# Banded attention and FFN on eight cores: k laid out by feature by the host and split in place

**Profiler page.** The page is one execution under the profiler, slowest core; times in us unless marked ns, Lnnn a source line. Parts: engine busy times, 40 slices in busy tenths (PEclk is TensorE's granted clock), DMA queues, the critical chain, the costliest instruction groups (busy, mean ns, idle before and its releaser), DMA issues.

```text
span 73.8 us, 2668 instructions; the slowest of 8 cores (72.1 to 73.8 us)
## 1 busy us (share of the span) xinstructions
PE 62.7 (85%) x952; PEld 46.6 (63%) x952; DVE 45.6 (62%) x108; ACT 37.8 (51%) x87; POOL 33.4 (45%) x68
## 2 busy tenths in 40 slices
PE   0899979789769999998798899678998999999830
PEld 0899967466546666565464566365886878889500
DVE  0726979997926767676583505667483963468760
ACT  3405969564445655655505654477127284465600
POOL 4800055596989397979293850120007373300000
PEclk9999999999999999999999999999999999999998
DMA  0394000065043524544342500000000000002203
GB/s 0 66 369 134 0 0 9 0 111 116 0 47 68 77 39 24 91 31 84 22 85 27 88 0 0 0 0 0 9 0 0 0 0 0 4 9 71 71 24 118
DMA packets 2316, 3.31 MB, mean 45 GB/s; under 512 B 256, under 2 KB 1664, under 8 KB 2304
## 3 DMA queue, kind: packets, MB, share of 16 engines
q0 software_dynamic: 864, 1.18, 12.4%
q1 hardware_dynamic: 1440, 1.97, 9.1%
HBM read 3.80 MB, written 0.52 MB: 59 GB/s over the span
## 4 chain that ended last, share of the span: by engine, by line
PE 70%; issue 10%; DVE 9%; POOL 3%; ACT 3%; DVEq 0%; POOLq 0%; ACTq 0%
PE psum L765 14%; PE psum L785 10%; PE psum L704 7%; PE psum L778 6%; PE psum L739 5%; PE psum L680 4%; PE psum L588 4%; PE psum L628 3%; PE psum L684 2%; PE psum L609 2%; PE psum L622 2%; PE psum L655 2%; DVE neg L427 2%; PE psum L719 2%; PE psum L725 1%
## 5 line engine op out<-in xcount | busy, mean ns | idle before, releaser
L326 ACT ACTIVATE probs<-psum 128x384 f32<-128x384 f32 x32 | 13.9, 488 | 6.7 <-PE psum L684 6.5
L273 POOL TENSOR_SCALAR_AFFINE_SELECT probs<-probs 128x256 f32<-128x256 f32 (+2 forms) x32 | 14.2, 477 | 5.8 <-ACT probs L326 5.8
L785 PE MATMUL psum<-ident 128*128 128x128 f32 x40 | 7.9, 382 | 2.2 <-POOL ident L230 2.2
L431 DVE TENSOR_REDUCE neg<-psum 128x4 f32<-128x768 f32 x8 | 7.6, 955 | 3.0 <-PE psum L629 3.0
L785 PEld LDWEIGHTS psum<-ident 128*128 128x128 f32 x40 | 7.5, 292 | 2.2 <-issue 2.1
L296 POOL TENSOR_TENSOR hl<-hf,hh 128x256 f16<-128x256 f32 x6 | 4.0, 669 | 10.4 <-DVE var L459 7.4
L346 ACT ACTIVATE gs<-psum 128x256 f32<-128x256 f32 (+1 forms) x13 | 4.8, 367 | 7.2 <-PE psum L765 6.9
L477 DVE SCALAR_TENSOR_TENSOR hf<-psum,gs 128x256 f32<-128x256 f32 (+1 forms) x13 | 5.1, 402 | 4.2 <-ACT gs L346 4.1
L330 ACT ACTIVATE heads<-psum 128x256 f32<-128x256 f32 x8 | 3.1, 384 | 8.9 <-PE psum L704 8.9
L704 PE MATMUL psum<-probs,vals 128*32 128x192 f32 x128 | 6.7, 330 | 0.6 <-POOL probs L273 0.3
L778 PE MATMUL psum<-wdT,hh 128*128 128x256 f16 x24 | 5.9, 272 | 0.7 <-issue 0.3
(11 more groups left out here) (95 smaller groups left out, 148.8 us busy)
## 6 DMA issues: line engine op xcount, KB each, us to landing
X<-x SPq DMA_DIRECT2D x2, 256.0 KB, 4.3
ctxs<-ctx SPq DMA_DIRECT2D x2, 256.0 KB, 4.5
out<-yo SPq DMA_DIRECT2D x4, 128.0 KB, 1.9
wgT<-wg POOLq DMA_DIRECT2D x2, 192.0 KB, 3.6
wuT<-wu POOLq DMA_DIRECT2D x2, 192.0 KB, 3.5
wdT<-wd POOLq DMA_DIRECT2D x2, 192.0 KB, 3.5
wpT<-wp SPq DMA_DIRECT2D x1, 256.0 KB, 3.2
bias_all<-bias SPq DMA_DIRECT2D x1, 128.0 KB, 3.8
```

Of the source, the lines that this page charges most:

```text
L273: nc.gpsimd.affine_select(out=p, in_=p, compare_op=ALU.is_ge, fill=0.0, base=base, pattern=[[0, size], [step, n]], channel_multiplier=cm). ...
L326: nc.scalar.activation(probs[:, n], bank_st(n)[:, 0:2 * BAND], ACT.Exp, scale=DH ** -0.5).then_inc(s_P, 1)
L431: nc.vector.tensor_reduce(max_into(g, 1), psum[:, INNER:INNER + 2, 0:2 * BAND].rearrange("p c (j k) -> p c j k", j=2), AX_X, ALU.max, nega ...
L785: mm(psum[:, SUMS, 0:P], ident[:], ident[:], start=True, stop=True)
```

**Old kernel.**

| what | before |
|---|---|
| time, median of 3 (range) | 77.32 us (75.78 to 77.57) |
| profiled execution: its time, its span | 75.35 us, 73.8 us |
| spans of the 8 cores | 72.1 to 73.8 us |
| busy PE, DVE, ACT, POOL | 62.7, 45.6, 37.8, 33.4 us |
| exponentials (L326), 128x384, each | 488 ns |
| copy of a turned group (L420, DVE), 128x1024, each | 690 ns |
| masks (L273), 128x256, each | 477 ns |
| loads of X and ctx, 256 KB each, issue to landing | 4.3 and 4.5 us |
| DMA packets, bytes | 2316, 3.31 MB |

**Reference program.**

```python
x = x + xattn(layernorm(x), ctx, ctx, W_proj, b_proj)   # x, ctx: 16 x 256 x 256
x = x + ffn(layernorm(x), w_gate, w_up, w_down)

# xattn: 16 heads of 16 features, band of 64 keys to either side
scores = einsum('bhqd,bhkd->bhqk', qh, kh) * HEAD ** -0.5
scores = where(|q - k| > 64, -inf, scores)
y = einsum('bhqk,bhkd->bhqd', softmax(scores), vh) @ W_proj.T + b_proj
# ffn: silu(x @ wg.T) * (x @ wu.T) @ wd.T, hidden width 768, int weights / 127
```

**Modification.** The host lays out the context a second time, as `ctx_by_feature`: for each group 128 rows (2 heads x 4 slots x 16 features) by 2 x 256 columns in f32, every feature four times, 256 KB a group. The kernel loads it group by group. ScalarE writes `khigh`, the f16 of ctxT in the two slots where `is_low` is 1 and zero in the other two; one subtraction `ctxT - khigh` writes `kslots` in f16 (high, high, low, low), on VectorE for group 0 and on GpSimd for groups 1 to 7. Only q is still turned, `stack` is half as wide. Group 3 is turned in step 0 in place of step 1. The first layer norm takes the roots of batch 0 tile by tile. The start has 14 filler matmuls in place of 18, step 0 has 3 in place of 2. The loads of ctx in rows come after the first neg copy. GpSimd does the subtractions of groups 4 to 7 behind the masks of groups 0 to 3.

```diff
-FILL_START, FILL_STEP = 18, 2
+FILL_START, FILL_STEP = 14, 3
-        kparts = sb("kparts", [P, NT, HEADS, 3, DH], F16)
-        stack = sb("stack", [P, G, 2, 2, T], F16)
+        stack = sb("stack", [P, G, 2, T], F16)
+        ctxT = sb("ctxT", [P, G, 2, T], F32)
+        khigh = sb("khigh", [P, G, 2, T], F16)
+        kslots = sb("kslots", [P, G, 2, T], F16)
+        is_low = sb("is_low", [P, 1], F32)
...
         def k_of(g, c, j):
-            return stack[rows(c), g, 1, j]
+            return kslots[rows(c), g, j]
...
 # SyncE
-                for b in range(B):
-                    sp.dma_start(X[:, t, :], ...)
-                    sp.dma_start(ctxs[:, t, :], ...)
+                x_load(0)
+                k_load(0)
+                k_load(1)
+                x_load(1)
+                k_load(2)
+                k_load(3)
                 sp.wait_ge(s_nc, 1)
+                ctx_load(0)
+                sp.dma_start(bias[:], bias_in.partition_broadcast(P)).then_inc(ld_bias, 16)
+                k_load(4)
+                sp.wait_ge(s_nc, 2)
+                k_load(5)
+                ctx_load(1)
+                sp.wait_ge(s_nc, 3)
+                k_load(6)
+                k_load(7)
+                sp.wait_ge(s_nc, 4)
                 sp.dma_start(wpT[:], wp_in).then_inc(ld_wp, 16)
...
 # GpSimd
+                nc.gpsimd.memset(vals[:, :, :, DH:VW], 1.0).then_inc(s_ones_v, 1)
+                def k_slots(g):
+                    pool.wait_ge(s_kh, g + 1)
+                    nc.gpsimd.tensor_tensor(kslots[:, g], ctxT[:, g], khigh[:, g], ALU.subtract).then_inc(s_k, 1)
...
-                pool.wait_ge(s_ql0, QT)
-                nc.gpsimd.memset(vals[:, :, :, DH:VW], 1.0).then_inc(s_ones_v, 1)
+                k_slots(1)
                 pool.wait_ge(s_half, 1)
                 pool.wait_ge(s_va1, 1)
                 nc.gpsimd.tensor_tensor(rstd1[:, QT:NT], var1[:], neghalf[:], ALU.pow).then_inc(s_rs1, 1)
-                k_low(1)
+                k_slots(2)
                 for i in range(QT, NT):
                     ...
+                k_slots(3)
                 values(0)
-                values(1)
...
                 for g in range(G - 1):
                     mask(g, GROUP if g < G - 2 else 2)
+                    if g + NG < G:
+                        k_slots(g + NG)
+                    if g == 1:
+                        values(1)
                     if g < 6:
                         weights(g // 2, g % 2)
                     if g < 4:
                         ...
                         add_bias(g)
...
 # ScalarE
+                def k_high(g):
+                    if g == 0:
+                        act.wait_ge(s_low, 3)
+                    act.wait_ge(ld_k[g], 16)
+                    nc.scalar.activation(khigh[:, g], ctxT[:, g], ACT.Copy, scale=is_low[:]).then_inc(s_kh, 1)
+                def root(i):
+                    act.wait_ge(s_mv1, i + 1)
+                    nc.scalar.activation(std1[:, i:i + 1], mv1[:, i, 1:2], ACT.Sqrt, bias=eps[:]).then_inc(s_std1, 1)
...
-                root()
+                root(0)
+                root(1)
                 k_high(0)
                 q_high(0)
                 q_high(1)
+                k_high(1)
                 ...
                 stacking(1)
-                k_high(1)
+                k_high(2)
                 stacking(2)
+                k_high(3)
                 q_high(2)
                 q_high(3)
                 for g in range(G):
                     ...
                     exps(g, range(0, 2))
                     exps(g, range(2, GROUP))
+                    if 1 <= g and g + 3 < G:
+                        k_high(g + 3)
...
 # VectorE
                 stats(0)
+                variance(0, st1, mv1, s_st1, s_mv1)
                 stats(1)
-                variance(0, st1, mv1, s_st1, s_mv1)
-                dve.wait_ge(s_std1, 1)
-                nc.vector.reciprocal(rstd1[:, 0:QT], std1[:]).then_inc(s_rs1, 1)
+                variance(1, st1, mv1, s_st1, s_mv1)
                 norm1(0)
                 norm1(1)
-                k_low()
+                k0_slots()
...
 # TensorE, turn_parts(g)
-                    for s, parts in ((1, kparts), (0, qparts)):
-                        for q in range(QT):
-                            ...
+                    for q in range(QT):
+                        pe.wait_ge((s_ql0, s_ql1)[b], q + 1)
+                        for j in range(2):
+                            for c in range(2):
+                                ...
+                                for half in range(2):
+                                    r, t = c * ROWS + half * VW, j * T + q * P
+                                    last = nc.tensor.transpose(bank_turn(g)[r:r + VW, t:t + P], part, ident_h[:])
...
 # TensorE, scores(g)
+                    if g == 0:
+                        pe.wait_ge(s_k0, 1)
+                    else:
+                        pe.wait_ge(s_k, g)
...
                     if k == 0:
                         turn_parts(2)
+                        turn_parts(3)
                         warm_up(FILL_STEP)
                         neg_turn(0)
                         continue
...
-                    if k + 2 < G:
+                    if 1 < k and k + 2 < G:
                         turn_parts(k + 2)
```

More of the change, by code:

```diff
@@ L64, in build_program @@
     ctx_in = dram("ctx", [P, NT, D], F32)
+    ctxT_in = dram("ctx_by_feature", [P, G, 2, T], F32)
     wp_in = dram("wp", [P, DT, D], F32)
@@ L134, in build_program @@
         ld_c = [sem(f"ctx_loaded{b}") for b in range(B)]
+        ld_k = [sem(f"k_loaded{g}") for g in range(G)]
         ld_wp, ld_bias = sem("proj_loaded"), sem("bias_loaded")
@@ L141, in build_program @@
         s_st1, s_mv1, s_std1, s_va1, s_rs1, s_xn1 = sem("stats1"), sem("mv1"), sem("std1"), sem("var1"), sem("rstd1"), sem("normed1")
-        s_qh, s_ql0, s_ql1, s_kh, s_kl, s_kl0 = sem("q_high"), sem("q0_low"), sem("q1_low"), sem("k_high"), sem("k1_low"), sem("k0_low")
+        s_rs0 = sem("rstd0")
+        s_qh, s_ql0, s_ql1, s_kh, s_k0, s_k = sem("q_high"), sem("q0_low"), sem("q1_low"), sem("k_high"), sem("k_group0"), sem("k_groups")
+        s_low = sem("is_low_ready")
         s_tn, s_stack, s_stackA = sem("turned"), sem("stacked"), sem("groups1_2_stacked")
@@ L173, in q_of @@
         def q_of(g, c, j):
-            return stack[rows(c), g, 0, j]
+            return stack[rows(c), g, j]
         def k_of(g, c, j):
-            return stack[rows(c), g, 1, j]
+            return kslots[rows(c), g, j]
         def bank_turn(g):
-            return psum[:, (TURN, STS[2], STS[1])[g] if g < 3 else TURN, :].bitcast(F16)
+            return psum[:, (TURN, STS[2], STS[1])[g] if g < 3 else TURN, 0:T].bitcast(F16)
         def bank_st(n):
@@ L210, in _, with x_load, ctx_load, k_load @@
             def _(sp):
-                for b in range(B):
+                def x_load(b):
                     t = slice(b * QT, (b + 1) * QT)
                     sp.dma_start(X[:, t, :], x_in[:, t, :]).then_inc(ld_x[b], 16)
+                def ctx_load(b):
+                    t = slice(b * QT, (b + 1) * QT)
                     sp.dma_start(ctxs[:, t, :], ctx_in[:, t, :]).then_inc(ld_c[b], 16)
-                sp.wait_ge(s_nc, 1)
+                def k_load(g):
+                    sp.dma_start(ctxT[:, g], ctxT_in[:, g]).then_inc(ld_k[g], 16)
+                x_load(0)
[4 more added lines that the diff above has]
+                k_load(3)
+                sp.wait_ge(s_nc, 1)
+                ctx_load(0)
[8 more added lines that the diff above has]
+                sp.wait_ge(s_nc, 4)
                 sp.dma_start(wpT[:], wp_in).then_inc(ld_wp, 16)
-                sp.dma_start(bias[:], bias_in.partition_broadcast(P)).then_inc(ld_bias, 16)
                 for i in range(NT):
@@ L303, in _ @@
                 nc.scalar.activation(warm[:], eps[:], ACT.Sqrt).then_inc(s_warm, 1)
[L305 to L313, removed]
+                def k_high(g):
[6 more added lines that the diff above has]
+                    nc.scalar.activation(std1[:, i:i + 1], mv1[:, i, 1:2], ACT.Sqrt, bias=eps[:]).then_inc(s_std1, 1)
                 def stacking(g):
                     act.wait_ge(s_tn, g + 1)
-                    nc.scalar.activation(stack[:, g].rearrange("p s j t -> p (s j t)"), bank_turn(g), ACT.Copy).then_inc(s_stackA, 1)
+                    nc.scalar.activation(stack[:, g].rearrange("p j t -> p (j t)"), bank_turn(g), ACT.Copy).then_inc(s_stackA, 1)
                 def q_high(i):
@@ L388, in _ @@
                 nc.vector.memset(neghalf[:], -0.5).then_inc(s_half, 1)
+                nc.vector.memset(is_low[:], 0.0).then_inc(s_low, 1)
+                dve.wait_ge(s_low, 1)
+                for c in range(2):
+                    nc.vector.memset(is_low[c * ROWS + 2 * DH:(c + 1) * ROWS], 1.0).then_inc(s_low, 1)
                 def stats(i):
@@ L393, in stats, with variance @@
```

(41 more changed lines are left out.)

**Predicted.** TensorE set the pace before; GpSimd's added subtractions were to delay group 3's masks and so its head sums by 2.1 us: 77.3 + 2.1 = 79.4, less small gains, 79.2 us, 8 times in 10 between 77.2 and 80.9 us.

**Outcome.** Change in run time: +8.3%.

| what | before | after |
|---|---|---|
| time, median (range), same chip | 76.55 us (75.43 to 77.57) | 81.94 us (81.64 to 82.19) |
| ratio, 95% interval | | 1.083 (1.077 to 1.089): slower |
| profiled execution: time, span | 75.35, 73.8 us | 81.83, 80.3 us |
| spans of the 8 cores | 72.1 to 73.8 us | 76.1 to 80.3 us |
| granted TensorE clock of the cores | 0.990 to 0.998 | 0.929 to 0.998 |

The account below looks back on a forecast made before the run.

Parts of the forecast that it names:

- The masks of group 3 end late: GpSimd's queue: without idle time after the first subtraction, group 3's masks end near 35.1 us, where they ended at 31.35 us.
- What follows is serial, so the delay reaches the end.: After group 3's head sums: heads copy, turning, division and last group's scores are serial, carrying the 2.1 us delay through.
- 77.3 + 2.1 = 79.4 us: Whole kernel: 77.3 us before plus group 3's head sums starting 2.1 us late, less a little for gains, 79.2 us.
- The savings that were forecast: TensorE: first scores 0.4 us earlier, turning halved by about 0.28 us a step; group 1's exponentials end 0.9 us earlier.
- The rival of 75.6 us: GpSimd's subtractions take nearer 0.6 us, group 4's high part comes earlier, TensorE's savings stand; faster by over 2%: 0.15.
- 1.7 us in hand: GpSimd before the change: masks of group 3 end at 31.35 us, their head sums start at 33.01 us.

**Why the prediction was right in direction and a third of the size.**

The main cause of the 5.4 us is GpSimd's queue: the subtractions of 1.155 us between the masks, the first of which waits for ScalarE's high part (the f16 part of k) behind the exponentials of group 1. With the subtractions of groups 4 to 7 given to VectorE the kernel took 77.4 us where the kernel before took 75.8 us on the same chip, and with only four such copies on ScalarE and subtractions on GpSimd added to the kernel before, no load or layout changed, it took 79.1 us against 75.8 us. The forecast was 79.2 us from 77.3 us, a ratio of 1.024; measured was 1.083.

- **The masks of group 3 end late, forecast for 35.1 us.** Right. On the core that kept its clock they ended at 34.98 us; the first subtraction began at 21.31 us (forecast 21.0), and GpSimd had no idle time from there on. The copies of group 3's heads, which follow the head sums, came at 36.10 us where they had come at 33.37 us, 2.7 us later (forecast 2.1).
- **"What follows is serial, so the delay reaches the end."** Right. The gap of 2.7 us stood unchanged at the next copy of heads (38.88 us before, 41.61 us after) and at the last ones, and that core ended at 76.1 us against 73.0 us.
- **The step that failed: 77.3 + 2.1 = 79.4 us, with TensorE's work priced at the rows of before.** The sum took the delay alone and let TensorE run at the full clock that it had had throughout the attention part. While it waits it idles, and then, on most cores, its clock is halved: on the slowest core it was busy 1.08 of 3 us, the granted clock then went to 0.64 and 0.50, and sixteen head-sum matmuls took 1.51 us for 0.86 us. The granted clock hangs on this idling: with group 4's load first, filler matmuls before three of the waits for the masks took away the falls behind those waits, and with the loads as they were and fillers in the front part as well every core stayed at 0.99 or more in two of four executions. In three executions of the changed kernel 21 of 24 cores had a mean clock below 0.96 and a median span of 78.4 us; the two at full clock had 75.7 and 76.1 us. The time is that of the slowest core, so one or two such falls on any core set it. The Trainium skill, in "TensorE: Matmul & The Clock Gate", section "What's actually happening", says that the throttled clock is the default and that activity releases it; this case's rows agree, at 1.2 and 2.4 GHz.
- **A second wait was left out.** The forecast had ScalarE's high part of group 4 start when the exponentials of group 1 end. On the slowest core it waited 2.52 us more for its load, which took 7.74 us from issue where the 256 KB loads of before took 4.3 and 4.5 us. The four cores on which this wait was 0.6 us or more had spans of 78.7 to 80.3 us, the other three with a fallen clock 77.6 to 78.3 us. Putting that load ahead of those of the context in rows and of the bias did not help (82.1 us): it moved the wait to GpSimd's copy of v, which then waited 0.5 to 4.0 us for its own load. What the landing of the loads is worth by itself stays open. In the kernel with fillers in all gaps the core that waited longest for the load (1.68 us) had the longest span, 78.3 us, against 76.4 to 77.3 us on cores where ScalarE did not wait.
- **The savings that were forecast are there but small.** The scores of group 0 began 0.4 us earlier, as forecast (9.8 us for 10.2 us, medians of the cores), and each turning has half the matmuls. The exponentials of group 1 ended 0.5 us earlier on the same core (forecast 0.9), and the high part took 0.72 us (estimate 0.6). With the subtractions on VectorE and fillers that kept the clock at 0.99 or more on 31 of 32 cores, the kernel still took 76.6 us against 75.3 us before, so the halved turning bought nothing that the time shows. ScalarE got 8 high parts of 0.716 us for 2 of 1.04 us; which of ScalarE's time, the loads, the fillers and the longer masks makes up the 1.3 us stays open.
- **The rival of 75.6 us**, subtractions of 0.6 us on contiguous data, fell: they took 1.155 us, as the one of before had.

How the loss divides between delay and clock is known by bounds. About 3 us are GpSimd's delay at full clock: 76.1 against 73.0 us on the full-clock core, and spans of 75.1 to 76.7 us against 72.1 to 73.8 us with the four copies and subtractions alone added to the kernel before. The rest is what the slowest core adds by its falls of the clock and by the landing of the loads, and these two were not separated. Fillers in all gaps brought the time from 81.6 to 82.2 us down to 79.1 and 79.9 us where no core's clock fell, their own cost included. Part of the falls is not GpSimd's: with the subtractions on VectorE some cores still had a mean clock of 0.92 to 0.98, and fillers in the front part, where TensorE now has less to turn, kept it up.

**What to carry to other kernels.**

Before work is moved from a busy TensorE to an engine whose queue also holds something that TensorE waits for, add up that queue from its first wait to the point where its product is wanted; 1.7 us in hand did not cover three operations of 1.155 us and the wait of 2.1 us before the first. An operation that waits for another engine may stand better behind work that is already due than ahead of it, which no run here tried. Moving one load ahead of others moves the wait for them too: look at who wants the loads that now come later. And price a new wait of TensorE twice, as the wait and as the half clock that may follow on some core, since on eight cores the slowest one sets the time.

**What the runs showed of the hardware.**

- The clock fell without any long stop of TensorE: on the slowest core its single longest wait was 1.9 us. Whether a core's clock fell differed between cores that ran the same program, 76.1 us at 0.998 beside 80.3 us at 0.931 in one execution.
- VectorE's subtraction of two f32/f16 rows of 512 took 0.683 us alone and 1.00 to 1.41 us while GpSimd was masking, and four masks took 2.40 us for 1.95 us. The Trainium skill, in "SBUF — State Buffer", section "SBUF: two separate sides", says that a VectorE operation with two SBUF inputs and a GpSimd operation that reads SBUF lock one another out of a shared port pair; the rows agree that they delay each other, by 0.3 to 0.7 us and 0.45 us.
- With loads of 256 KB issued close together on all eight cores, those of k landed in 3.6 to 7.7 us on the slowest core of the changed kernel.
